# Expert layer of a Flamingo block on one Trainium2 core: scatters written out, a result ring of eight, and sixteen experts per register load

## The chip, the cores and the metric

The kernel runs on one core of a Trainium2 chip. The metric is the device time of one execution in microseconds (us), taken as the median of several runs. Next to the runs there is one profiled execution, whose span (first to last instruction) is cut into the rows quoted below. The engines are named as the profile names them: PE is the matrix engine and PEld its weight loads, DVE the vector engine, ACT the scalar engine, POOL the GpSimd engine, SP the engine that here only issues DMAs. A name with a q behind it (PEq, PEldq, POOLq, SPq) is that engine's sequencer: register instructions, branches and the issuing of DMAs, which are not counted as busy.

## What is computed

Two decoder layers over 32 sequences of 112 tokens (3584 tokens, width 256): each is a gated cross-attention followed by a gated feed-forward part. Only the last part matters for the change, a mixture of 64 experts of which each token takes 8:

```python
aff = xf @ centroids.T
_, idx = jax.lax.top_k(aff + expert_biases, TOP_K)          # TOP_K = 8
w = jax.nn.sigmoid(jnp.take_along_axis(aff, idx, axis=1))
w = w / (jnp.sum(w, axis=-1, keepdims=True) + 1e-08)
cw = jnp.zeros((T, E)).at[jnp.arange(T)[:, None], idx].add(w)
h = jax.nn.silu(jnp.einsum('td,edf->etf', xf, W_up))        # W_up   64 x 256 x 128
y = jnp.einsum('etf,efd->etd', h, W_down)                   # W_down 64 x 128 x 256
routed = jnp.einsum('etd,te->td', y, cw)
```

## The kernel before

`build_kernel` runs six phases one behind the other, each a block of its own with all engines meeting at its end: `setup`, `layer0_phase`, `layer1_phase` (which also routes the tokens: GpSimd scatters each token's row eight times, once per chosen expert, into the buffer `expert_rows`), `tables`, `expert_phase` and `combine_phase` (which reads the eight results of each token and adds them). The change lies in `expert_phase`.

`tables` has cut the rows of all experts into N = 288 tiles of 128 rows, each belonging to one expert, and left in the SBUF tensor `table` two integers per tile: its expert and its first row. `expert_phase` handles the tiles in order on a pipeline over five engines:

- SP (`load`, line 1831) waits until the result eight tiles back is made, reads the tile's first row from `table` into a register, and fetches the tile's rows into one of RB = 8 buffers `xr`.
- PE turns the rows (`turn_rows`, line 1862), multiplies them by the expert's first matrix (`up`, line 1869), turns the hidden values (`turn_hidden`, line 1877) and multiplies by the second matrix (`down`, line 1882). In one step it does `turn_rows` of tile n+2, `down` of n-2, `up` of n+1 and `turn_hidden` of n. The expert's number is in a register (`from_table`, line 1823), which addresses the weights in SBUF. Within a round of TURN = 16 tiles each expert is loaded once, in the step before its first use; at the turn of a round its first step loads the number of tile n-2 anew beside that of n+1.
- DVE copies the turned values out of PSUM (lines 1925, 1932) and turns the row's target number into an integer in `dest` (line 1931).
- ACT applies the silu (line 1949) and scales the result into one of RES = 4 buffers `res` (line 1955), after waiting that the scatter four tiles back has landed.
- POOL waits for the result with a tiny addition (`pool_wait_apart`, line 58, which is line 61 in the rows) and then issues the indirect DMA that scatters the 128 rows of `res` into `expert_results` (line 1848). POOL also waits for its own earlier addition (`carried`), so that the small tensor `spare` isn't overwritten.

All engines run 16 tiles, then a hardware loop of 16 rounds of 16 tiles each, then 16 tiles more (`tiles`, line 1804; PE has its own copy, `round`). So waits inside the loop are against values worked out in registers. There are 18 rounds in all.

Of the kernel before, what the change touches and what calls it, by code (L numbers as in the profile page):

```python
# [6 lines left out]
F32 = mybir.dt.float32  # L7
U32 = mybir.dt.uint32
# [4 lines left out]
P = 128  # L13
# [30 lines left out]
def wait(eng, sem, value):  # L44

    if isinstance(value, int) and value <= 0:
        return
    eng.wait_ge(sem, value)  # L48
# [9 lines left out]
def pool_wait_apart(pool, sem, value, spare, n):  # L58

    wait(pool, sem, value)  # L60
    return pool.tensor_tensor(spare[:, 2 + n:3 + n], spare[:, 0:1], spare[:, 1:2], ALU.add)
# [1711 lines left out]
def expert_phase(nc, t, w, bank, rows_d, results_d, table, wup, wdn):  # L1773
# [4 lines left out]
    D = t["x"].shape[2]  # L1778
# [1 line left out]
    CAP, N = experts_shape(t)  # L1780
    RB = 8
    TURN = 16
    RES = 4
    CC = D // P
    with ExitStack() as es:
        def sem(name):
            return es.enter_context(nc.semaphore(name))
# [8 lines left out]
        res_out = [sem(f"results_out{b}") for b in range(RES)]  # L1796
        x_turned, xT_out, upped, silued = sem("x_turned"), sem("xT_out"), sem("upped"), sem("silued")
        h_turned, hT_out, downed, res_made = sem("h_turned"), sem("hT_out"), sem("downed"), sem("res_made")
        spare_set, carried = sem("spare_set"), sem("carried")
        dest = es.enter_context(nc.sbuf_tensor("dest", [P, RB], U32))  # L1800
        spare = es.enter_context(nc.sbuf_tensor("spare", [P, 2 + RES], F32))
        ident = w["ident"]

        def tiles(body):

            def f(eng):
                for b in range(TURN):
                    body(b, b % RB)
                with eng.Fori(1, N // TURN - 1) as m:
                    for b in range(TURN):  # L1810
                        body(m * TURN + b, b % RB)
                for b in range(TURN):
                    body(N - TURN + b, b % RB)
            return f

        def inside(n):
# [6 lines left out]
        def from_table(engine, n, column, most):  # L1823
            return nc.values_load(table[0:1, bass.ds(n * 2 + column, 1)], engines=(engine,), min_val=0, max_val=most,
                                  skip_runtime_bounds_check_because="the table is made with a minimum against this bound")

        with nc.Block() as block:

            @block.sync
            def _(sp):  # L1830
                def load(n, b):
                    wait(sp, res_made, n - RB + 1)
                    row = from_table(mybir.EngineType.SP, n, 1, E * CAP)
                    sp.dma_start(xr[:, b, :], rows_d[bass.ds(row, P), :]).then_inc(x_in[b], 16)

                tiles(load)(nc.sync)

            @block.gpsimd
            def _(pool):

                nc.gpsimd.memset(spare[:], 0.0).then_inc(spare_set, 1)
                pool.wait_ge(spare_set, 1)

                def body(n, b):

                    wait(pool, carried, n - RES + 1)
                    pool_wait_apart(pool, res_made, n + 1, spare, b % RES).then_inc(carried, 1)
                    nc.gpsimd.indirect_dma_start(results_d, bass.IndirectOffsetOnAxis(ap=dest[:, b:b + 1], axis=0),  # L1848
                                                 res[:, b % RES, :], None, bounds_check=results_d.shape[0] - 1,
                                                 oob_is_err=False).then_inc(res_out[b % RES], 16)  # L1850

                tiles(body)(nc.gpsimd)
                for b in range(RES):
                    pool.wait_ge(res_out[b], 16 * (N // RES))

            @block.tensor
            def _(pe):
                def turn_rows(n, b):

                    pe.wait_ge(x_in[b], passes(n, b, RB) + 16)  # L1860
                    for c in range(CC):
                        mm = pe.transpose(bank[b % 2][:, c * P:(c + 1) * P], xr[:, b, c * P:(c + 1) * P], ident[:])  # L1862
                    mm.then_inc(x_turned, 1)

                def up(n, b, e):

                    pe.wait_ge(xT_out, n + 1)
                    for c in range(CC):
                        mm = pe.matmul(bank[2 + b % 2][:, :P], xrT[:, b % 2, c * P:(c + 1) * P],  # L1869
                                       wup[:, bass.ds(e, 1), c * P:(c + 1) * P].rearrange("p o f -> p (o f)"),  # L1870
                                       start=(c == 0), stop=(c == CC - 1))
                    mm.then_inc(upped, 1)

                def turn_hidden(n, b):

                    pe.wait_ge(silued, n + 1)
                    pe.transpose(bank[4 + b % 2][:, :P], hid[:, b % 2, :], ident[:]).then_inc(h_turned, 1)

                def down(n, b, e):

                    pe.wait_ge(hT_out, n + 1)
                    pe.matmul(bank[6 + b % 2][:, :D], hidT[:, b % 2, :], wdn[:, bass.ds(e, 1), :].rearrange("p o d -> p (o d)"),
                              start=True, stop=True).then_inc(downed, 1)

                def round(base):


                    experts = {}

                    def expert(b):  # L1890
                        if b not in experts:
                            experts[b] = from_table(mybir.EngineType.PE, base + b, 0, E - 1)
                        return experts[b]

                    for b in range(TURN):
                        n = base + b
                        if inside(n + 1):
                            expert(b + 1)
                        if inside(n - 2):
                            expert(b - 2)  # L1900
                        if inside(n + 2):
                            turn_rows(n + 2, (b + 2) % RB)
                        if inside(n - 2):
                            down(n - 2, (b - 2) % RB, expert(b - 2))
                        if inside(n + 1):
                            up(n + 1, (b + 1) % RB, expert(b + 1))
                        turn_hidden(n, b % RB)

                turn_rows(0, 0)
                turn_rows(1, 1)  # L1910
                up(0, 0, from_table(mybir.EngineType.PE, 0, 0, E - 1))
                round(0)
                with nc.tensor.Fori(1, N // TURN - 1) as m:
                    round(m * TURN)
                round(N - TURN)
                for n in (N - 2, N - 1):
                    pe.wait_ge(res_made, n - 1)
                    down(n, n % RB, from_table(mybir.EngineType.PE, n, 0, E - 1))

            @block.vector  # L1920
            def _(dve):
                def keep_xT(n, b):

                    dve.wait_ge(x_turned, n + 1)
                    nc.vector.tensor_copy(xrT[:, b % 2, :], bank[b % 2][:, :D]).then_inc(xT_out, 1)  # L1925

                def keep_hT(n, b):


                    dve.wait_ge(h_turned, n + 1)  # L1930
                    nc.vector.tensor_copy(dest[:, b:b + 1], xr[:, b, D:D + 1])
                    nc.vector.tensor_copy(hidT[:, b % 2, :], bank[4 + b % 2][:, :P]).then_inc(hT_out, 1)

                keep_xT(0, 0)
                keep_xT(1, 1)

                def body(n, b):
                    if inside(n + 2):
                        keep_xT(n + 2, (b + 2) % RB)
                    keep_hT(n, b)  # L1940

                tiles(body)(nc.vector)

            @block.scalar
            def _(act):
                def silu(n, b):

                    act.wait_ge(upped, n + 1)
                    nc.scalar.activation(hid[:, b % 2, :], bank[2 + b % 2][:, :P], ACT.Silu).then_inc(silued, 1)

                def keep_result(n, b):

                    wait(act, res_out[b % RES], passes(n, b, RES))
                    act.wait_ge(downed, n + 1)
                    nc.scalar.activation(res[:, b % RES, :], bank[6 + b % 2][:, :D], ACT.Copy, scale=xr[:, b, D + 1:D + 2]).then_inc(res_made, 1)  # L1955

                silu(0, 0)

                def body(n, b):
                    if inside(n - 2):  # L1960
                        keep_result(n - 2, (b - 2) % RB)
                    if inside(n + 1):
                        silu(n + 1, (b + 1) % RB)

                tiles(body)(nc.scalar)
                keep_result(N - 2, RB - 2)
                keep_result(N - 1, RB - 1)
# [124 lines left out]
```

## Time and profile before

| | us |
|---|---|
| median of 3 runs | 2782.75 |
| lowest and highest run | 2773.04, 2786.19 |
| the profiled execution, its time | 2786.57 |
| the profiled execution, its span | 2784.8 |

The page of the profile gives for each engine its busy time in the span: PE 2416.5 us, DVE 1796.0, ACT 1486.8 and POOL 839.0. The span holds very different stages, so these shares say little about one of them. The expert phase is the stretch from about 2224 to 2640 us; what is read below is read there. A group of the view of one line lists the instructions of that line (duration as min/median/max in nanoseconds), what its engine sat idle for ahead of them, and who waited for them.

### The profile page before, as it was taken

The page shows a single profiled execution, that of the slowest core. Times are in us where ns is not written, and L with a number is a line of the kernel's source. Part 1 is how long each engine was busy: PE and PEld are TensorE (multiplying, and loading weights), DVE is VectorE, ACT ScalarE, POOL GpSimd, SP SyncE. Part 2 cuts the span into 40 slices and gives each one's busy share as a digit, 9 for nine tenths or more (in the row PEclk, how much of TensorE's full clock was granted, in tenths as well). Part 3 has the DMA queues.
Part 4 walks back from the last instruction along what each step waited for, and adds up shares of the span by engine and source line. Part 5 has one row for each costly group of instructions (what it writes and reads, how often), then busy time and mean ns, then how long its engine had stood idle before and what let it go on. Part 6 is the DMA issues. An engine that isn't in the chain of part 4 may idle for free. (4 is left out here: it accounts for less than half of the span.)

```text
span 2784.8 us, 69019 instructions
## 1 busy us (share of the span) xinstructions
PE 2416.5 (87%) x19912; PEld 1833.7 (66%) x19913; DVE 1796.0 (64%) x5655; ACT 1486.8 (53%) x4492; POOL 839.0 (30%) x1334
## 2 busy tenths in 40 slices
PE   4999999999997999999999999999995099999700
PEld 2777777777775676777677767677773088888600
DVE  2777777777772566777766677667774055555478
ACT  1766666666662666566666566665662044444300
POOL 0000000000000033233333233332334078888711
PEclk9999999999997999999999999999997599999955
DMA  3000000000004011111111111111111855555399
GB/s 119 17 24 23 15 23 23 23 23 15 23 15 137 18 41 39 33 42 42 35 42 34 37 42 37 40 39 34 40 31 44 249 169 175 173 180 174 94 271 256
DMA packets 150950, 201.48 MB, mean 72 GB/s; under 512 B 23480, under 2 KB 120138, under 8 KB 147282
## 3 DMA queue, kind: packets, MB, share of 16 engines
q1 hardware_dynamic: 111826, 125.23, 16.0%
q0 software_dynamic: 26112, 59.02, 6.3%
q10 hardware_dynamic: 12928, 16.29, 2.0%
q8 instruction: 32, 0.52, 0.1%
q14 instruction: 52, 0.43, 0.1%
HBM read 118.21 MB, written 90.61 MB: 75 GB/s over the span
## 5 line engine op out<-in xcount | busy, mean ns | idle before, releaser
L1256 ACT ACTIVATE prob<-bank,nmax 112x375 f32<-112x375 f32 x512 | 295.9, 583 | 113.2 <-DVE nmax L1359 110.8
L1848 POOL DMA_INDIRECT expert_results<-res,dest x288 | 286.3, 994 | 50.9 <-issue 36.6
L650 ACT ACTIVATE prob<-bank,nmax 112x375 f32<-112x375 f32 x512 | 291.7, 590 | 14.4 <-DVE nmax L732 7.8
L732 DVE TENSOR_REDUCE nmax<-bank 112x1 f32<-112x375 f32 x512 | 259.7, 539 | 29.5 <-PE bank L486 29.4
L1634 POOL DMA_INDIRECT expert_rows<-rows,ids x256 | 244.7, 956 | 80.2 <-issue 80.1
L1359 DVE TENSOR_REDUCE nmax<-bank 112x1 f32<-112x375 f32 x512 | 255.4, 541 | 20.3 <-PE bank L1073 20.3
L1955 ACT ACTIVATE res<-bank,xr 128x256 f32<-128x256 f32 x288 | 136.4, 473 | 213.7 <-DMA expert_results<-res,dest 133.3
L1609 POOL TENSOR_TENSOR stats<-stats,neg_half 112x1 f32<-112x1 f32 x64 | 35.7, 557 | 662.2 <-DVE stats L1390 662.0
L493 PE MATMUL bank<-ident,prob 112*125 112x112 f32 x1536 | 229.3, 276 | 3.6 <-ACT prob L650 2.9
L899 POOL TENSOR_TENSOR stats<-stats,neg_half 112x1 f32<-112x1 f32 x64 | 35.5, 554 | 649.8 <-DVE stats L762 649.6
L493 PEld LDWEIGHTS bank<-ident,prob 112*125 112x125 f32 x1536 | 205.2, 192 | 26.8 <-issue 9.3
L1143 PE MATMUL bank<-ctxT,wk 128*128 128x375 f32 x512 | 219.5, 512 | 2.6 <-DVE ctxT L1429 1.2
L1080 PEld LDWEIGHTS bank<-ident,prob 112*125 112x125 f32 x1536 | 196.2, 189 | 33.5 <-issue 22.9
L1262 ACT COPY pT<-bank 125x336 f32<-125x336 f32 x512 | 201.5, 451 | 21.9 <-PE bank L1080 20.4
L1080 PE MATMUL bank<-ident,prob 112*125 112x112 f32 x1536 | 209.3, 272 | 0.2 <-ACT pT L1262 0.2
L1073 PE MATMUL bank<-kT,qT 64*112 64x375 f32 x1024 | 194.6, 498 | 2.9 <-ACT prob L1256 2.9
L1862 PE MATMUL bank<-ident,xr 128*128 128x128 f32 x576 | 117.0, 285 | 90.8 <-DMA xr<-expert_rows 69.9
L1151 PE MATMUL bank<-wv,ctxT 128*125 128x512 f32 x384 | 190.9, 606 | 0.9 <-ACT vals L1284 0.7
L1869 PEld LDWEIGHTS bank<-wup,xrT 128*128 128x128 f32 x1152 | 174.9, 192 | 15.1 <-issue 0.4
L1925 DVE COPY xrT<-bank 128x256 f32<-128x256 f32 x288 | 120.6, 419 | 94.4 <-PE bank L1862 89.7
L1869 PE MATMUL bank<-wup,xrT 128*128 x1152 | 176.5, 276 | 0.0
L1106 PE MATMUL bank<-pT,vals 125*64 125x112 f32 x3072 | 175.4, 263 | 0.7 <-DVE oT L1380 0.5
(228 smaller groups left out, 5255.1 us busy)
## 6 DMA issues: line engine op xcount, KB each, us to landing
xr<-expert_rows SPq DMA_DIRECT2D x288, 129.0 KB
got<-expert_results SPq DMA_DIRECT2D x32, 896.0 KB, 12.3
ctxn<-in_ctx_dram SPq DMA_DIRECT2D x64, 187.5 KB
wdn<-in_L_ffn_W_down_dram SPq DMA_DIRECT2D x8, 1024.0 KB, 12.0
x_and_h_in<-stage SPq DMA_DIRECT2D x32, 224.0 KB, 2.3
xt<-x_and_h_in SPq DMA_DIRECT2D x32, 224.0 KB, 2.7
expert_results<-res,dest POOLq DMA_INDIRECT x288
expert_rows<-zeros SPq DMA_DIRECT2D x33, 129.0 KB, 7.2
```

Source lines behind the costliest of these rows:

```text
L493: mm = pe.transpose(pt_bank[n % 2][:KP, c * NQ:(c + 1) * NQ], prob[:, n % RING, c * KP:(c + 1) * KP], ident[:NQ, :NQ])
L650: nc.scalar.activation(prob[:, n % RING, :NK], s_bank[r][:NQ, :NK], ACT.Exp, bias=nmax[:, r:r + 1], accum_out=rsum[:, par, h:h + 1]).then_ ...
L732: nc.vector.tensor_reduce(nmax[:, r:r + 1], s_bank[r][:NQ, :NK], AX, ALU.max, negate=True).then_inc(maxed, 1)
L1073: pe.matmul(s_bank[r][:NQ, :NK], qT[par][rows_of, p, :], kT[par][rows_of, p, :], start=True, stop=True).then_inc(scored, 1)
L1080: mm = pe.transpose(pt_bank[n % 2][:KP, c * NQ:(c + 1) * NQ], prob[:, n % RING, c * KP:(c + 1) * KP], ident[:NQ, :NQ])
L1143: mm = pe.matmul(misc[:, :NK], w["wk1"][:, p * P:(p + 1) * P], ctxT[par][:], start=True, stop=True)
L1256: nc.scalar.activation(prob[:, n % RING, :NK], s_bank[r][:NQ, :NK], ACT.Exp, bias=nmax[:, r:r + 1], accum_out=rsum[:, par, n:n + 1]).then_ ...
L1262: nc.scalar.copy(pT[:, n % PT_RING, :], pt_bank[n % 2][:KP, :KC * NQ]).then_inc(kept_act, 1)
L1359: nc.vector.tensor_reduce(nmax[:, r:r + 1], s_bank[r][:NQ, :NK], AX, ALU.max, negate=True).then_inc(maxed, 1)
L1634: nc.gpsimd.indirect_dma_start(rows_d, bass.IndirectOffsetOnAxis(ap=ids[:, k:k + 1], axis=0), rows[:, k, :], None).then_inc(scattered, 16)
L1848: nc.gpsimd.indirect_dma_start(results_d, bass.IndirectOffsetOnAxis(ap=dest[:, b:b + 1], axis=0), res[:, b % RES, :], None, bounds_check=r ...
L1869: mm = pe.matmul(bank[2 + b % 2][:, :P], xrT[:, b % 2, c * P:(c + 1) * P], wup[:, bass.ds(e, 1), c * P:(c + 1) * P].rearrange("p o f -> p ...
```

## The change

Three things are changed in `expert_phase`, and nothing outside of it. GpSimd's loop is written out: 288 indirect DMAs, each waiting by itself on `res_made` against a constant, without the addition ahead of it and without `carried` and `spare`. The ring of results gets 8 buffers instead of 4, and `dest` 16 columns instead of 8. PE no longer loads one expert's number at a time: at the start of each round one register load fetches the numbers of all tiles that the round uses (19 in a middle round, 18 in the first and the last).

```diff
-    RES = 4
+    RES = 8
+    DEST = 16
...
-                def body(n, b):
-
-                    wait(pool, carried, n - RES + 1)
-                    pool_wait_apart(pool, res_made, n + 1, spare, b % RES).then_inc(carried, 1)
-                    nc.gpsimd.indirect_dma_start(results_d, bass.IndirectOffsetOnAxis(ap=dest[:, b:b + 1], axis=0),
-                                                 res[:, b % RES, :], None, bounds_check=results_d.shape[0] - 1,
-                                                 oob_is_err=False).then_inc(res_out[b % RES], 16)
-
-                tiles(body)(nc.gpsimd)
+                for n in range(N):
+                    pool.wait_ge(res_made, n + 1)
+                    nc.gpsimd.indirect_dma_start(results_d, bass.IndirectOffsetOnAxis(ap=dest[:, n % DEST:n % DEST + 1], axis=0),
+                                                 res[:, n % RES, :], None, bounds_check=results_d.shape[0] - 1,
+                                                 oob_is_err=False).then_inc(res_out[n % RES], 16)
...
-                    def expert(b):
-                        if b not in experts:
-                            experts[b] = from_table(mybir.EngineType.PE, base + b, 0, E - 1)
-                        return experts[b]
-
+                def experts_of(first, count):
+
+                    of = table[0:1, bass.ds(first * 2, 2 * count)].rearrange("o (n k) -> o n k", k=2)[:, :, 0]
+                    _, loaded = nc.values_load_multi_w_load_instructions(
+                        of, engines=(mybir.EngineType.PE,), min_val=0, max_val=E - 1,
+                        skip_runtime_bounds_check_because="the table is made with a minimum against this bound")
+                    return loaded
+
+                def round(base, first, last):
+                    before, behind = 0 if first else 2, 0 if last else 1
+                    loaded = experts_of(base - before, before + TURN + behind)
                     for b in range(TURN):
                         n = base + b
...
-                        if inside(n - 2):
-                            down(n - 2, (b - 2) % RB, expert(b - 2))
-                        if inside(n + 1):
-                            up(n + 1, (b + 1) % RB, expert(b + 1))
+                        if not (first and b < 2):
+                            down(n - 2, (b - 2) % RB, loaded[before + b - 2])
+                        if not (last and b == TURN - 1):
+                            up(n + 1, (b + 1) % RB, loaded[before + b + 1])
                         turn_hidden(n, b % RB)
```

## Rows read from the trace of the kernel before

**Rows 1.** Busy time by stage: expert phase's start, its steady part, its end.

```profile
core 0: us, PE busy (x) PEld busy (x) DVE busy (x) ACT busy (x) POOL busy (x), PEclk, DMA share, GB/s
2224.00:2234.90 10.90, 8.02 (x39) 7.11 (x40) 3.51 (x12) 3.02 (x7) 0.28 (x2) 0.58 0.35 99
2234.90:2637.70 402.80, 370.58 (x2555) 328.29 (x2554) 203.40 (x852) 187.58 (x571) 345.49 (x575) 1.00 0.54 165
```

**Rows 2.** The view of line 1848, the scatters.

```profile
L1848 POOLq MOVE  x288: 29/29/38, 2234.1 to 2634.8; - x144
L1848 POOL DMA_INDIRECT expert_results<-res,dest x288: 989/994/1048, 2234.9 to 2637.7; - x144
```

**Rows 3.** Timeline of POOL: start and duration in us, [idle before <-releaser].

```profile
2245.63 0.99 POOL L1848 DMA_INDIRECT expert_results<-res,dest  x1 [0.54 <-ACT res L1955]
2246.64 0.22 POOL L61 TENSOR_TENSOR spare<-spare 128x1 f32<-128x1 f32 x1
2247.02 0.99 POOL L1848 DMA_INDIRECT expert_results<-res,dest  x1 [0.16 <-issue]
2248.04 0.21 POOL L61 TENSOR_TENSOR spare<-spare 128x1 f32<-128x1 f32 x1
2248.41 0.99 POOL L1848 DMA_INDIRECT expert_results<-res,dest  x1 [0.16 <-issue]
...
2391.74 0.99 POOL L1848 DMA_INDIRECT expert_results<-res,dest  x1 [0.17 <-issue]
2392.76 0.21 POOL L61 TENSOR_TENSOR spare<-spare 128x1 f32<-128x1 f32 x1
2394.46 1.00 POOL L1848 DMA_INDIRECT expert_results<-res,dest  x1 [1.49 <-issue]
```

**Rows 4.** Waits between 2224 and 2645 us: us in total, times, longest.

```profile
ACT res L1955 <- DMA expert_results<-res,dest: 133.3, 164, 2.7
POOL spare L61 <- ACT res L1955: 10.6, 2, 10.0
```

**Rows 5.** Timeline of PE, one undisturbed tile near the start.

```profile
2236.14 0.27 PE L1877 MATMUL bank<-ident,hid 128*128 128x128 f32 x1
2236.25 0.38 PE L1862 MATMUL bank<-ident,xr 128*128 128x128 f32 x2
2237.34 0.27 PE L1877 MATMUL bank<-ident,hid 128*128 128x128 f32 x1
```

**Rows 6.** Timeline of POOL in the earlier phase: scatters without an addition between them.

```profile
2130.90 0.94 POOL L1634 DMA_INDIRECT expert_rows<-rows,ids  x1 [0.30 <-issue]
2132.15 0.94 POOL L1634 DMA_INDIRECT expert_rows<-rows,ids  x1 [0.30 <-issue]
...
2137.13 0.94 POOL L1634 DMA_INDIRECT expert_rows<-rows,ids  x1 [0.30 <-issue]
```

**Rows 7.** Timeline of PE across the turn of a round.

```profile
2295.21 0.27 PE L1877 MATMUL bank<-ident,hid 128*128 128x128 f32 x1
2296.54 0.43 PE L1862 MATMUL bank<-ident,xr 128*128 128x128 f32 x2 [1.05 <-issue]
...
2297.73 0.27 PE L1877 MATMUL bank<-ident,hid 128*128 128x128 f32 x1
2298.34 0.43 PE L1862 MATMUL bank<-ident,xr 128*128 128x128 f32 x2 [0.34 <-issue]
```

**Rows 8.** Register loads and the loop's branch on PE's sequencer: views of lines 1824, 1913.

```profile
L1824 PEldq TENSOR_LOAD <-table x342: 297/305/657, 2227.6 to 2631.9; - x171
L1913 PEldq FUSED_REGOPS  x16: 78/78/88, 2250.7 to 2586.8; - x16
L1913 PEldq ALU_OP  x16: 32/32/32, 2273.3 to 2608.7; - x16
L1913 PEldq COMPARE_BRANCH  x16: 76/208/223, 2273.4 to 2608.8; - x16
```

**Rows 9.** Timeline at the end of the phase.

```profile
2637.66 0.99 POOL L1848 DMA_INDIRECT expert_results<-res,dest  x1 [0.16 <-issue]
2645.92 0.35 SPq L2002 DMA_DIRECT2D got<-expert_results  x1
```

More of the change, by code:

```diff
@@ L1798, in expert_phase @@
         h_turned, hT_out, downed, res_made = sem("h_turned"), sem("hT_out"), sem("downed"), sem("res_made")
-        spare_set, carried = sem("spare_set"), sem("carried")
-        dest = es.enter_context(nc.sbuf_tensor("dest", [P, RB], U32))
-        spare = es.enter_context(nc.sbuf_tensor("spare", [P, 2 + RES], F32))
+        dest = es.enter_context(nc.sbuf_tensor("dest", [P, DEST], U32))
         ident = w["ident"]
@@ L1807, in f @@
                 for b in range(TURN):
-                    body(b, b % RB)
+                    body(b, b)
                 with eng.Fori(1, N // TURN - 1) as m:
                     for b in range(TURN):
-                        body(m * TURN + b, b % RB)
+                        body(m * TURN + b, b)
                 for b in range(TURN):
-                    body(N - TURN + b, b % RB)
+                    body(N - TURN + b, b)
             return f
@@ L1833, in load @@
                     row = from_table(mybir.EngineType.SP, n, 1, E * CAP)
-                    sp.dma_start(xr[:, b, :], rows_d[bass.ds(row, P), :]).then_inc(x_in[b], 16)
+                    sp.dma_start(xr[:, b % RB, :], rows_d[bass.ds(row, P), :]).then_inc(x_in[b % RB], 16)
                 tiles(load)(nc.sync)
@@ L1839, in _ @@
             def _(pool):
-                nc.gpsimd.memset(spare[:], 0.0).then_inc(spare_set, 1)
-                pool.wait_ge(spare_set, 1)
-                def body(n, b):
-                    wait(pool, carried, n - RES + 1)
-                    pool_wait_apart(pool, res_made, n + 1, spare, b % RES).then_inc(carried, 1)
-                    nc.gpsimd.indirect_dma_start(results_d, bass.IndirectOffsetOnAxis(ap=dest[:, b:b + 1], axis=0),
-                                                 res[:, b % RES, :], None, bounds_check=results_d.shape[0] - 1,
-                                                 oob_is_err=False).then_inc(res_out[b % RES], 16)
-                tiles(body)(nc.gpsimd)
+                for n in range(N):
[3 more added lines that the diff above has]
+                                                 oob_is_err=False).then_inc(res_out[n % RES], 16)
                 for b in range(RES):
@@ L1883, in down @@
                               start=True, stop=True).then_inc(downed, 1)
-                def round(base):
-                    experts = {}
-                    def expert(b):
-                        if b not in experts:
-                            experts[b] = from_table(mybir.EngineType.PE, base + b, 0, E - 1)
-                        return experts[b]
+                def experts_of(first, count):
[4 more added lines that the diff above has]
+                    return loaded
@@ L1895, in round @@
+                def round(base, first, last):
+                    before, behind = 0 if first else 2, 0 if last else 1
+                    loaded = experts_of(base - before, before + TURN + behind)
                     for b in range(TURN):
                         n = base + b
-                        if inside(n + 1):
-                            expert(b + 1)
-                        if inside(n - 2):
-                            expert(b - 2)
-                        if inside(n + 2):
+                        if not (last and b >= TURN - 2):
@@ L1902, in round @@
                             turn_rows(n + 2, (b + 2) % RB)
-                        if inside(n - 2):
-                            down(n - 2, (b - 2) % RB, expert(b - 2))
-                        if inside(n + 1):
-                            up(n + 1, (b + 1) % RB, expert(b + 1))
+                        if not (first and b < 2):
+                            down(n - 2, (b - 2) % RB, loaded[before + b - 2])
+                        if not (last and b == TURN - 1):
+                            up(n + 1, (b + 1) % RB, loaded[before + b + 1])
@@ L1907, in round @@
                         turn_hidden(n, b % RB)
+                    return loaded[-2:]
                 turn_rows(0, 0)
                 turn_rows(1, 1)
-                up(0, 0, from_table(mybir.EngineType.PE, 0, 0, E - 1))
-                round(0)
+                up(0, 0, experts_of(0, 2)[0])
+                round(0, True, False)
                 with nc.tensor.Fori(1, N // TURN - 1) as m:
-                    round(m * TURN)
-                round(N - TURN)
+                    round(m * TURN, False, False)
@@ L1916, in _ @@
+                ends = round(N - TURN, False, True)
                 for n in (N - 2, N - 1):
                     pe.wait_ge(res_made, n - 1)
-                    down(n, n % RB, from_table(mybir.EngineType.PE, n, 0, E - 1))
+                    down(n, n % RB, ends[n - N])
             @block.vector
@@ L1930, in keep_hT @@
                     dve.wait_ge(h_turned, n + 1)
-                    nc.vector.tensor_copy(dest[:, b:b + 1], xr[:, b, D:D + 1])
+                    nc.vector.tensor_copy(dest[:, b:b + 1], xr[:, b % RB, D:D + 1])
                     nc.vector.tensor_copy(hidT[:, b % 2, :], bank[4 + b % 2][:, :P]).then_inc(hT_out, 1)
@@ L1938, in body @@
                     if inside(n + 2):
-                        keep_xT(n + 2, (b + 2) % RB)
+                        keep_xT(n + 2, b)
                     keep_hT(n, b)
@@ L1954, in keep_result @@
                     act.wait_ge(downed, n + 1)
-                    nc.scalar.activation(res[:, b % RES, :], bank[6 + b % 2][:, :D], ACT.Copy, scale=xr[:, b, D + 1:D + 2]).then_inc(res_made, 1)
+                    nc.scalar.activation(res[:, b % RES, :], bank[6 + b % 2][:, :D], ACT.Copy, scale=xr[:, b % RB, D + 1:D + 2]).then_inc(res_made, 1)
                 silu(0, 0)
```

## The prediction

> **What bounds the kernel now.** The change touches one stage, so I read that stage alone. First the busy time by stage [rows 1]: between the first scatter (2234.90 us) and the last (2637.70), POOL has 345 of 403 us busy and PE 371. PE's number is inflated, since its matmuls overlap, so I ask next which engine keeps a constant beat. POOL does [rows 3]: 0.99 us for a scatter, 0.02 to the small addition, 0.21 for that, 0.16 to the next scatter, together 1.39 us, whether a round turns or not. From the first scatter to the last [rows 1, 2, 9] there are 402.75 us and 287 steps, so 1.403 each: 287 x 1.39 = 398.9, and 3.8 of hiccups, namely two stalls of 2.71 - 1.39 = 1.32 us (one of the two is in [rows 3], the scatter at 2394.46) and 1.1 us near the start. The third view is who waits for whom [rows 4]: ACT waits 133.3 us in all for scatters to land before it may reuse one of the four result buffers, while POOL waited for ACT but twice, 10.0 of its 10.6 us before the first result. So the beat of the stage is GpSimd's, and the others are held back through the full ring. PE left alone takes 2237.34 - 2236.14 = 1.20 to 1.21 us for a tile [rows 5], I take 1.205; that is the next bound. The clock is not in question: 1.00 granted in this stretch, the 2.4 GHz level [rows 1].
>
> **The change, part by part. 1, the scatters.** 288 additions of 0.21 go, with the gaps on both sides; in place of 0.02 + 0.21 + 0.16 = 0.39 between two scatters stands whatever POOL needs from one indirect DMA to the next. No scatter of before follows a scatter directly in this stage. The bounds are 0.16, the gap after an addition [rows 3], and 0.54, the gap in the first line of [rows 3], where the wait had only just been met. The nearest row is of the earlier phase, where eight scatters stand back to back without an addition [rows 6]: 0.94 us each, 0.30 to 0.31 between them, (2137.13 - 2130.90) / 5 = 1.246 from start to start, so the gap is 0.305. I take that, because it is the same kind of instruction behind the same kind. A scatter of this stage then steps at 0.994 [rows 2] + 0.305 = 1.30 us, a round of 16 at 20.8 instead of 16 x 1.403 = 22.45. The first instruction on POOL that waits is now the DMA itself; queued behind it are only later scatters, so nobody else is held. The register move of 29 ns per scatter [rows 2] ran ahead on POOL's sequencer and should do so still. The loop on POOL goes, and gives nothing, since turns of a round cost its beat nothing.
>
> The sum for POOL: 287 x 1.30 = 372.8, the two stalls kept at 2.6, and 2.3 us for the start (twice the 1.1 of now, because POOL has less of a backlog there to live on): 377.7 against 402.75, a gain of 25.0.
>
> **2, the ring of eight** moves no instruction. It lets ACT and PE run up to four results further ahead. While POOL sets the beat this is worth nothing on average; it covers hiccups, and it keeps silu from being late. Its price is none: SP's loads wait for `res_made` as before, and `dest` with 16 columns follows the longer ring.
>
> **3, the register loads.** PE's sequencer has 342 loads of one value each, 305 ns [rows 8]; 19 loads remain, 18 of them at the start of a round. A load in the middle of a round lies ahead of its use beside running matmuls and mostly costs nothing. At the turn it is bare: from `turn_hidden` at 2295.21 to the next matmul at 2296.54 are 1.33 us where 0.11 is usual, so 1.22 are lost [rows 7, 5]; 0.61 of that is two loads, 0.61 the branch, register work and the late silu [rows 8]. The tile after it loses 0.61 - 0.11 = 0.50 more [rows 7], with a load in it; that goes. So PE's round will be 16 x 1.205 + 0.61 + T = 19.9 + T, with T the time of one load of 19 values. **No row shows such a load.** Lower bound: one value's, 0.305. Upper: 19 times it, 5.80. I take one whole load plus 18 register operations of 32 ns, the ALU_OP of [rows 8], since I hold it likelier that the values come with one request than that each makes its own: T = 0.305 + 0.58 = 0.88. That choice is the weak point of the forecast. It gives PE 20.8 a round, level with POOL's 20.8. POOL stays the bound up to T = 20.8 - 19.9 = 0.9; up to T = 22.45 - 19.9 = 2.55 the kernel still gains, that is up to (2.55 - 0.305) / 18 = 125 ns for each further value. As two engines at the same pace disturb each other I take off 2 us of the gain, and stay with **23 us**.
>
> **4, start and end.** The first scatter comes without the addition, some 0.2 us sooner, and a memset goes that is off the path. At the end the last scatter starts at 2637.66 and the next phase reads at 2645.92 [rows 9]; that wait for landing stays. Nothing outside the stage moves.
>
> **Against which time.** The profiled execution took 2786.57 us (span 2784.8), so it would be 2763.6 after; the median of the runs is 3.8 us lower, so 2782.75 - 23 = 2760. The runs differ by 13 us among themselves, and about 0.5%, some 14 us, is what a measurement of this kernel can tell from no change.
>
> **The rivals.**
>
> A2, POOL's gap is the short one. If the dispatch after a scatter needs 0.16 as after an addition, POOL steps at 1.154, 18.5 a round, and PE is the bound: with T at its lower bound 20.2 a round, a gain of 18 x (22.45 - 20.2) = 40 us, so 2742. Against it stand the 0.30 gaps of [rows 6], constant over the whole phase.
>
> C, the step is off by as much as it gains. Either the DMA that waits on itself starts as late as the addition and its gaps took (0.39), which keeps 1.39 and so 22.2 a round, or T lies near 2.55 and PE takes over GpSimd's old pace. Both give 2783, within 10 us to either side; a wait that costs the 0.54 of [rows 3] each time would give 1.53 x 16 = 24.5 a round, and then +37. For it: every addition had only 0.16 behind it, so the wait was never on the DMA. Against it: in a full ring the semaphore has long been met.
>
> B, the slower one: **each value makes its own trip.** A load of one value takes 305 ns on a sequencer whose plain register instructions take 32 to 78 [rows 8], so at least 227 of it are the trip to SBUF and back. If the sequencer waits for each trip before it starts the next, T = 0.078 + 19 x 0.227 = 4.4 us, bare at every turn since no matmul of the next round may be issued before it. PE's round is then 24.3, and POOL and all others wait: 18 x (24.3 - 22.45) = +33, so 2816; if the sequencer reaches the turn 0.5 us before PE runs dry, +24. It decides from 125 ns a value on, which is half of the trip. The rows can't rule it out: for it, that even a lone load is mostly trip; against it, that the instruction takes all values in one and nothing shows that trips don't overlap. The Trainium skill speaks for B ("Runtime: NRT & Kernel Launch", Instruction fetch mechanics): a register load costs some 200 ns per register even in bulk; by that T would be an estimated 3.8 us and the time 2805. The same skill has a sentence the other way ("DMA: Bandwidth & Descriptors", Latency and other measured facts): a load has a floor of some 600 ns, and compilers take four values at once to spread it. The single load of 305 ns here is under that floor and over the 200, so neither figure is shown by this trace.
>
> **How the numbers follow.** The forecast (POOL and PE level, a gain of 14 to 30) gets 0.49; A2 0.06; C 0.18; B 0.27. So faster 0.55, same 0.18, slower 0.27. The likeliest case alone lies between 2752 and 2769. The range for 8 in 10 leaves out most of A2 below and the far part of B (T toward 5.8, +58) above: 2745 to 2816.
>
> **What would show it.** Right: scatters 1.30 us apart, start to start, without an addition between them; one load on PEldq per round of 0.6 to 1.2 us; PE's gap at a turn near 1.5 us and no second gap in the next tile; ACT still waiting for landings. Wrong by B: that load 2.8 us or more, a PE gap as long at each of the 17 turns, the long POOL waits for ACT behind it. Wrong by C: POOL's gap at 0.39 or more between scatters with the ring full. Wrong by A2: gaps under 0.2 and PE without holes save at the turns.

## The result, and the profile after

The changed kernel is slower: a median of 2856.79 us over 9 runs against 2783.01 over 10 runs of the kernel before, ratio 1.0266, 95% interval 1.0246 to 1.0286. The forecast was 2760 and the range ended at 2816; the measured time lies beyond it, further out on the side of rival B than B itself.

The profiled execution has a span of 2866.1 us, 81.3 more than before. From the first to the last scatter it takes 2715.2 - 2242.4 = 472.9 us where it took 402.8 [rows 1], so 70.1 of the 81.3 lie there. The first scatter comes 14.0 us after the phase's first row load, before it was 10.3: another 3.7. The remaining 7.5 are outside the stage (the phases ahead take 3.8 longer, those behind 3.7); over all profiles of this study the stretch behind the last scatter, whose code no kernel changes, took between 132 and 151 us, so single profiles are compared by the stretch between the scatters. 70.1 + 3.7 = 73.8 agrees with the difference of the medians, 2856.79 - 2783.01 = 73.8.

First the busy time by stage of the kernel after, for that stretch and for the 14 us ahead of the turn of a round and the 7 us across it (columns as in [rows 1]):

```profile
2242.40:2715.30 472.90, 387.67 (x2560) 362.43 (x2559) 198.70 (x854) 193.23 (x571) 281.23 (x288) 0.89 0.46 141
2405.00:2419.00 14.00, 11.52 (x87) 10.82 (x85) 6.69 (x30) 6.61 (x20) 10.65 (x12) 1.00 0.64 199
2419.00:2426.00 7.00, 4.48 (x17) 4.11 (x18) 1.20 (x4) 1.23 (x3) 1.25 (x2) 0.56 0.13 46
```

Two things are new beside [rows 1]. POOL has gone from 345 to 281 us busy in a stretch that is 70 us longer, so it is no longer the one that keeps the beat. And the column PEclk says 0.89 where it said 1.00: within a round the clock stands at the 2.4 GHz level, across the turn mostly at the 1.2 GHz level.

The register load's own line and that of the scatters (the views of lines 1879 and 1841 of the kernel after, which answer to [rows 8] and [rows 2]), and POOL's wait for results (us in total, times, longest; it answers to [rows 4]):

```profile
L1879 PEldq TENSOR_LOAD <-table x19: 718/5030/5532, 2231.4 to 2685.4; - x19
L1841 POOL DMA_INDIRECT expert_results<-res,dest x288: 976/980/1052, 2242.4 to 2715.2; - x144
...
POOL expert_results L1841 <- ACT res L1943: 224.9, 134, 80.8
```

A load of 19 values takes 5.03 us, not 0.88. The 224.9 us of POOL's wait can't be set against the 10.6 of [rows 4] as they stand: 80.8 of them lie ahead of the first result, where the kernel before waited for its first result too, and each of the others holds the 0.30 us that POOL takes between two scatters in any case. What POOL lost by waiting is told by its step: the stretch is 472.9 - 287 x 1.284 = 104 us longer than its scatters one behind the other. For the kernel before the same difference is 3.8 us.

PE across the turn (timeline, columns as in [rows 5]); it answers to [rows 7]:

```profile
2416.25 0.27 PE L1868 MATMUL bank<-ident,hid 128*128 128x128 f32 x1
2421.52 0.68 PE L1853 MATMUL bank<-ident,xr 128*128 128x128 f32 x2 [5.00 <-issue]
2422.00 1.06 PE L1873 MATMUL bank<-wdn,hidT 128*128 x2
...
2423.71 0.42 PE L1868 MATMUL bank<-ident,hid 128*128 128x128 f32 x1
...
2426.05 0.42 PE L1868 MATMUL bank<-ident,hid 128*128 128x128 f32 x1
```

From `turn_hidden` at 2416.25 to the next matmul are 5.27 us where 0.11 is usual. Then the same four steps that took 1.09 us from 2236.25 to 2237.34 [rows 5] take 2421.52 to 2423.71, that is 2.19, and the next tile 2.34 instead of 1.205: the same matmuls at half the pace, under a granted clock of 0.56 over these 7 us. So the hole costs 5.16 and the slow clock behind it 1.10 + 1.13 and some 0.3 in the third tile. The register load of this turn took 5.30 us and ended 0.15 us before the next matmul; so the hole is the load. Over all rounds the medians of the steps are 7.23 us for the tile with the turn in it, 2.35 and 1.50 for the two behind, 1.205 to 1.21 for the thirteen others: a round of 16 tiles takes 26.7 instead of 22.4 (means of the middle rounds).

POOL at the same place, which answers to [rows 3]:

```profile
2417.01 0.98 POOL L1841 DMA_INDIRECT expert_results<-res,dest  x1 [0.30 <-issue]
2418.30 0.98 POOL L1841 DMA_INDIRECT expert_results<-res,dest  x1 [0.30 <-issue]
2424.36 0.98 POOL L1841 DMA_INDIRECT expert_results<-res,dest  x1 [5.08 <-ACT res L1943]
```

Inside a round the scatters stand 2418.30 - 2417.01 = 1.29 us apart with 0.30 between them, as forecast from [rows 6]. At the turn POOL has used up its backlog and waits.

### The profile page after: what moved, and what is told of

The parts are those of the page before. It is cut to its first block and busy times, and to the rows that moved or that the text cites. A ratio compares the mean times of both kernels' runs of the same rounds, so it can differ in the third digit from the quotient of the medians.

```text
span 2866.1 us, 67737 instructions
## 1 busy us (share of the span) xinstructions
PE 2434.5 (85%) x19912; PEld 1868.2 (65%) x19913; DVE 1791.7 (63%) x5655; ACT 1494.7 (52%) x4492; POOL 775.7 (27%) x1045
## 5 line engine op out<-in xcount | busy, mean ns | idle before, releaser
L1841 POOL DMA_INDIRECT expert_results<-res,dest x288 | 282.2, 980 | 272.5 <-ACT res L1943 224.9
L1853 PE MATMUL bank<-ident,xr 128*128 128x128 f32 x576 | 123.2, 299 | 153.4 <-issue 83.5
L1860 PEld LDWEIGHTS bank<-wup,xrT 128*128 128x128 f32 x1152 | 190.9, 208 | 20.0 <-issue 0.6
L1860 PE MATMUL bank<-wup,xrT 128*128 x1152 | 190.0, 291 | 0.2 <-issue 0.2
L1873 PE MATMUL bank<-wdn,hidT 128*128 x576 | 189.6, 414 | 0.0
```

## The experiments

### Which part of the change makes the loss

Theory 1: all of the loss is the long register load, and the rest of the change gains what the forecast said. Theory 2: the written-out scatters, with six times the code on POOL's queue and the wait on the DMA itself, carry a part of it. Four kernels take the parts one at a time.

**e1_scatters_ring8**: scatters written out and the ring of eight, with the single register loads of before.

```diff
-                    loaded = experts_of(base - before, before + TURN + behind)
...
+                    def expert(b):
+                        if b not in experts:
+                            experts[b] = from_table(mybir.EngineType.PE, base + b, 0, E - 1)
+                        return experts[b]
```

> Keeps the written-out scatters, the ring of eight and dest of 16; the register loads are those of before, one value each. Theory 1 (the whole loss is the long register load, the rest of the change gains as forecast): scatters 1.28 us apart inside a round, PE's round 16 x 1.205 + about 1.7 at the turn = 21.0 us, no drop of the clock inside the stage; 18 x (22.4 - 21.0) = 25 us faster than before, 2758, ratio 0.991. Theory 2 (the written-out scatters carry part of the loss, by code fetched or by waits on the DMA itself): at or above 2783, ratio 1.00 or more.

Measured: 2755.84 us, ratio 0.9888 (0.9850 to 0.9927). The timeline of POOL and the view by stage of this kernel:

```profile
2421.07 0.98 POOL L1841 DMA_INDIRECT expert_results<-res,dest  x1 [0.30 <-issue]
2422.36 0.98 POOL L1841 DMA_INDIRECT expert_results<-res,dest  x1 [0.30 <-ACT res L1945]
...
2239.30:2616.90 377.60, 357.50 (x2556) 326.79 (x2555) 199.79 (x852) 191.21 (x571) 281.17 (x287) 1.00 0.59 176
```

The scatters step at 1.284 us, at a turn they come at most 0.5 us late where the kernel after waits 5, and the stretch takes 377.6 us. Theory 1 is right on this part. The sum for POOL in the prediction was 377.7, but its terms were not these: 287 x 1.284 is 368.5, and the other 9.1 us are two stalls and some waits. The two stalls, at the 114th and the 220th scatter, make 4.4; these scatters begin 3.4 us after their results are made, where one that waits for its result begins 0.8 us after, so they are not waits for PE, and the prediction had kept them at 2.6. The waits near the start and at the turns make 4.7, because PE with 20.9 us a round is now a little slower than POOL with 16 x 1.284 = 20.55.

**e1_load_alone**: the kernel before with the load of 19 values and nothing else changed (the PE part of the diff alone).

> Before with the one register load per round and nothing else changed. Theory 1: PE sets the beat at 26.8 us a round, scatters with their addition at 1.39 wait for it, so the time is that of the changed kernel, 2857, ratio 1.026 (1.022 to 1.030). Theory 2: the load carries a part only, ratio 1.005 to 1.018.

Measured: 2876.23 us, ratio 1.0306 (1.0258 to 1.0354). The load alone makes all of the loss, and a little more, just above the 1.030 that I had allowed. With POOL's slower step and the ring of four ACT waits for landings again (77.0 us, against none in the kernel after), and the tile with the turn takes 7.67 us instead of 7.23. That is 17 x 0.44 = 7.5 of the some 11 us by which the ratios differ; that the late results delay the turn is my reading, and what makes the rest was not followed up.

**e1_scatters_ring4** (`RES = 4` in e1_scatters_ring8) and **e1_ring_only** (`RES = 8` and `DEST = 16` with the looped scatters and their additions, single loads):

> As e1_scatters_ring8 but with four result buffers. If the ring is only a cushion: 2760 to 2768, some 3 to 8 us behind the ring of eight, with ACT still waiting over 100 us for landings. If the ring matters at the shorter step (four buffers are 5.1 us, and a scatter needs its 0.98 us and some 2 to 3 to land): 2770 to 2783, most of the gain gone.

> Before with a ring of eight (and dest of 16 columns, which it needs); scatters in the loop with their addition, single loads. Theory 1: POOL keeps its step of 1.39 us and so the time, 2780 (2776 to 2785), ratio 0.999; ACT's waits for landings shrink because PE runs ahead first, and the late tiles after a turn vanish without any gain.

Measured: 2765.31 us, ratio 0.9931 (0.9908 to 0.9954), and 2779.56 us, ratio 0.9976 (0.9955 to 0.9997). The written-out scatters carry 0.7% by themselves. In the second kernel POOL keeps its step of 1.39 us and the stretch takes 398.9 us where 402.8 stood: the ring takes out hiccups, which is all that it can do while POOL sets the beat. ACT's waits for landings shrank as expected, from 133.3 to 93.8 us, but the late tiles behind a turn did not vanish: the three steps from the turn on are 2.29, 1.58 and 1.45 us where they were 2.31, 1.54 and 1.45. Beside the shorter step it is worth 382.7 - 377.6 = 5 us of the stretch: with four buffers ACT still waits 32.6 us for landings, not the 100 that I had expected, since PE and no longer POOL is the slower one there.

### What the load's time goes by

**e2_halves** and **e2_fours**: the same 19 values in two loads (11 and 8) and in four (7, 4, 4 and 4).

```diff
-                    loaded = experts_of(base - before, before + TURN + behind)
+                    loaded = list(experts_of(base - before, before + 8 + 1))
                     for b in range(TURN):
                         n = base + b
+                        if b and b % 8 == 0:
+                            more = min(8, TURN + behind - b - 1)
+                            loaded += experts_of(n + 1, more)
```

> The changed kernel with the load of a round cut in two: 11 values at the turn, 8 more ahead of the ninth tile; the number of values is the same. If the time of a load goes by its values (0.265 us each, 5.03 us for 19) and the rest of the loss by round is the clock that falls in a hole of 6 us: loads of 2.9 and 2.1 us, holes too short for the clock to fall, PE's round 26.8 - 1.4 = 25.2 us (24.8 to 25.6), time 2828. If the clock falls in holes of 3 us too: 26.5, time 2852. If a load had a large fixed part, two loads would cost nearly twice one: over 2880.

> The changed kernel with the load of a round in four pieces: 7 values at the turn, 4 ahead of every fourth tile. By the values alone: loads of 1.86 and 1.06 us; the three inside the round begin some 0.5 us before PE runs dry, so PE's round is 19.3 + 1.9 + 1.0 + 3 x 0.6 = 24.0 us, time 2807 (2795 to 2815). If short loads inside a round hide wholly as single ones do: 22.2, time 2775.

Measured: 2820.36 us, ratio 1.0128 (1.0111 to 1.0145), and 2795.20 us, ratio 1.0030 (1.0016 to 1.0043). For e2_halves, the view of the loads' line (duration min/median/max in ns over all its sizes), the view by stage from the second round on, and PE's two holes of a round:

```profile
L1879 PEldq TENSOR_LOAD <-table x37: 719/2233/3190, 2234.3 to 2655.1; - x37
...
2270.00:2670.70 400.70, 331.22 (x2406) 308.59 (x2404) 185.67 (x803) 179.49 (x537) 264.80 (x271) 1.00 0.52 156
...
2432.02 0.43 PE L1853 MATMUL bank<-ident,xr 128*128 128x128 f32 x2 [2.89 <-issue]
...
2443.30 0.43 PE L1853 MATMUL bank<-ident,xr 128*128 128x128 f32 x2 [1.37 <-issue]
```

The medians by size in the middle rounds are 0.305 us for one value [rows 8], 1.18 for four, 2.09 for seven, 2.18 for eight, 2.98 for eleven, 5.03 for nineteen: 0.26 to 0.30 us for each value, with next to nothing in common to all. (Ahead of the first round two values take 0.72, and the 18 of the first and the last round of the kernel after 4.05 and 4.28, so 0.36 and 0.23 to 0.24 each.) Taking several values of this table in one instruction saves next to nothing. What pieces do save is cover: the load of eight inside the round has cost the tile 1.59 us of its 2.18, the fours 0.6 of 1.18 each, so some 0.6 us of a load lie beside work that PE still has. Single loads of 0.305 fit into that, which agrees with their costing nothing inside a round. And in e2_halves the tiles behind a hole are not slow (1.21 us), with PEclk 1.00 from the second round on: 2.99 + 1.59 + 19.28 = 23.9, as measured. Both rounds came out shorter than I had expected (23.9 us for 24.8 to 25.6, and 23.1 for 24.0).

The granted clock did not hold behind every short hole. It fell to 0.50 behind one turn of 17 in e2_halves, the first, and behind three of e2_fours, whose holes at the turn are near 2.0 us: those three rounds took 24.8 to 24.9 us. Behind the holes of near 5 us of the kernel after it fell at all 17.

**e2_packed**: the table in two planes, so that the values of a load lie side by side. **e4_packed_aligned**: the same with two words of padding ahead.

```diff
-                    of = table[0:1, bass.ds(first * 2, 2 * count)].rearrange("o (n k) -> o n k", k=2)[:, :, 0]
+                    of = table[0:1, bass.ds(first + 2, count)]      # e2_packed: first
...
```

> The changed kernel with the table laid out in two planes, so that the 19 expert numbers of a load lie side by side in SBUF instead of in every second word. If each value makes a trip of its own: still 5.0 us a load, 2857 (plus 1 to 5 us for writing the table in single words). If it is the stride that keeps the values from coming together: loads under 1.5 us, time 2755 to 2775.

> As e2_packed (expert numbers side by side), with two words of padding ahead, so that the loads of the middle rounds begin at a multiple of 64 bytes from the start of the table and that of the first round no longer does. In e2_packed the one load that began at such a place took 1.38 us for 18 values, all others 4.3 to 5.4. If the start of the run of words decides: middle loads 1.2 to 1.6 us, the first one back at 4 or more, PE's round about 21.7 us, time 2768 (2755 to 2780), the clock not falling. If that one load was quick for another reason (its address is a constant and not in a register, or no DMA ran beside it): middle loads still 5, time 2855.

Measured: 2855.11 us, ratio 1.0247 (1.0230 to 1.0264), and 2784.09 us, ratio 0.9983 (0.9966 to 1.0001). The views of the loads' line, e2_packed first (all of its loads, then the two ahead of its middle rounds), then e4_packed_aligned with its view by stage:

```profile
L1880 PEldq TENSOR_LOAD <-table x19: 732/5068/5393, 2239.7 to 2692.7; - x19
...
L1880 PEldq TENSOR_LOAD <-table x2: 732/1054/1376, 2239.7 to 2240.8; - x2
```

```profile
L1880 PEldq TENSOR_LOAD <-table x19: 725/2229/4067, 2236.5 to 2616.0; - x19
...
2247.10:2641.90 394.80, 356.96 (x2556) 333.56 (x2555) 196.69 (x852) 191.68 (x571) 281.15 (x288) 0.98 0.59 169
```

Lying side by side alone changes nothing. But the load of the first round of e2_packed, the only one of its length that begins at the table's start, took 1.38 us for 18 values, and with the padding, by which every middle load begins at a multiple of 16 words, the middle loads fall to 2.23 us (1.94 to 2.54) and the first one, now two words past such a place, rises to 4.07. So for these long loads the place decides, not the constant address nor the quiet DMAs; and it takes both, since the first load of the kernel after, in every second word from the table's start, took 4.05. A load of two values from the table's start is not quicker than elsewhere (0.73 us). I had expected 1.2 to 1.6 us and 2768; the direction was right, the size not. And the clock, which was not to fall, fell behind four of the 17 turns (0.98 over the stretch): their rounds took 23.3 to 23.4 us, the others 21.3 to 22.4. Loads that began 2 and 14 words past a multiple of 16 were slow; finer steps were not tried, so a multiple of 4 or 8 words would explain the runs as well. Why these loads are quick stays open: if 16 values came in one trip and the others alone, a nineteenth value would add 0.27 us to the 1.61 that 18 take in the last round, and not 0.62. Even so it is no gain over single loads, which PE covers.

### What the clock costs

**e4_kept_warm**: six matmuls of 512 columns ahead of each load, into a PSUM bank that is free at that point.

```diff
+                    if not first:
+                        for k in range(6):
+                            pe.matmul(bank[0][:], ident[:], wdn[:, 0:2, :].rearrange("p e d -> p (e d)"), start=True, stop=True)
                     loaded = experts_of(base - before, before + TURN + behind)
```

> The changed kernel with six matmuls of 512 columns (0.85 us each at the full clock, results unused) put ahead of each round's load but the first, so that PE has 5.1 us of work while its sequencer loads. If the clock that falls in the hole costs the rest of the round's loss beside the load (26.8 = 19.3 + 5.0 + 2.4): the clock stays at 1.00, the matmuls run beside the load, a round takes 24.7 us, time 2821 (2812 to 2832). If the clock costs nothing or PE's queue takes in only one or two matmuls ahead: the six add to the round, 27 to 32 us, time 2860 to 2950.

Measured: 2827.76 us, ratio 1.0145 (1.0114 to 1.0175), 29 us under the kernel after although it does more (33 by the stretches, 440.1 and 472.9). The timeline of PE at a turn, and the view by stage:

```profile
2435.87 5.32 PE L1888 MATMUL bank<-wdn,ident 128*128 128x512 f32 x12
2441.02 0.42 PE L1853 MATMUL bank<-ident,xr 128*128 128x128 f32 x2
...
2442.21 0.27 PE L1868 MATMUL bank<-ident,hid 128*128 128x128 f32 x1
...
2247.60:2687.70 440.10, 435.57 (x2760) 364.96 (x2758) 196.96 (x852) 191.17 (x571) 281.16 (x287) 1.00 0.51 151
```

The added work fills the hole from 2435.87 to 2441.02 and the load (4.95 us, median) runs beside it; behind it the tile takes 2442.21 - 2441.02 = 1.19 us to `turn_hidden`, where the kernel after took 2.19; the clock stays at 1.00. A round takes 24.8 us instead of 26.7, so holding the clock gave back 1.9 us a round, some 32 in all. That is a little less than the slow tiles cost (1.10 + 1.13 + 0.3 = 2.5 at the turn shown), in part since the added work adds 5.15 us to the tile and the hole in its place was 4.94 (median). The Trainium skill ("TensorE: Matmul & The Clock Gate", HAM oscillation) describes a kernel in which PE is left idle between bursts and comes back at half its clock each time. The kernel after agrees, with 5.16 us of idling and two tiles at 2.19 and 2.34 us behind it; the shorter holes of the section above were followed by slow tiles only now and then.

### A version that beats both

**e3_turn32** (run again as e4_turn32 beside e4_turn16, which is e1_scatters_ring8 again): `TURN = 32` in e1_scatters_ring8, so half as many turns.

> e1_scatters_ring8 with rounds of 32 tiles on all engines, so half the turns; single loads. If the turn of 1.7 us is all that keeps PE behind POOL's 1.284 us: POOL sets the beat, 16 tiles in 20.55 us instead of 20.9, 6 us less, 2750. If a loop body twice as long is fetched anew at each of its 8 turns: as much or more than that is lost again, 2756 to 2775.

> e1_scatters_ring8 once more, beside e4_turn32 on the same chip: 2756, ratio 0.989.

> e3_turn32 once more, beside e4_turn16 on the same chip. If the halved turns are worth the 6 us between PE's 20.9 and POOL's 20.55 us a round: 5 to 6 us under e4_turn16. If the turns were already covered by the ring of eight: the same within 2 us.

Measured: 2750.65 us, ratio 0.9880 (0.9860 to 0.9899), and in the second pair 2756.57 (0.9903, 0.9878 to 0.9929) beside 2763.79 (0.9917, 0.9896 to 0.9938). The profiles have the stretch at 371.6 and 373.3 us beside 377.5: a gain of 4 to 6 us, as PE's 20.9 against POOL's 20.55 us a round had promised. The medians of the second pair, 7.2 us apart, agree but don't show it, since the intervals overlap; both are clearly faster than the kernel before.

## Why the prediction was wrong

**The view of the kernel before** was right: POOL's step of 1.39 us set the beat. Taking it to 1.284 took 25.2 us off the stretch (402.8 to 377.6 in e1_scatters_ring8), where part 1 had put 25.0. That the two agree so closely is in part luck: the step came out 4.3 us better over the stretch than 287 x 1.30, the waits and stalls 4.2 us worse than the 4.9 put down for them. By the runs of that kernel the gain was 31 us in one set and 23 in the other.

**Part 1, the scatters:** right, by the row that was nearest in kind. The gap between two scatters is 0.30 as in [rows 6]; neither bound (0.16, 0.54) came about, and so neither A2 nor the half of C that has the scatters start late. The scatter itself is 0.980 instead of 0.994.

**Part 2, the ring:** I had it at nothing; it is worth 5 us beside the short step and some 4 in hiccups without it.

**Part 3, the load, is where it failed.** T was put at 0.88 us between bounds of 0.305 and 5.80, by the thought that the values come with one request. It is 5.03: each value costs nearly a whole load. With that PE's round is far over POOL's, POOL runs out of results at every turn, and the gain of part 1 is never seen. I had called it the weak point and had the two rows side by side that should have warned: a single load of 305 ns on a sequencer whose other instructions take 32 to 78 is nearly all trip. The rest of the sum is about right: by the prediction the kernel breaks even at T = 2.55, and e4_packed_aligned with 2.23 is at 0.998 of the kernel before. The Trainium skill's sentence ("Runtime: NRT & Kernel Launch", Instruction fetch mechanics) that a register load costs about 200 ns per register even in bulk was nearer than my own choice (0.265 here, from SBUF). The Trainium skill's other sentence ("DMA: Bandwidth & Descriptors", Latency and other measured facts), a floor of some 600 ns that the compiler unrolls fourfold to spread, is not what this table shows (0.305 us for one value, 1.18 for four).

**Rival B had the mechanism, but its price was short in two places.** The three signs named for it came: a load of over 2.8 us, a hole as long at each of the 17 turns, POOL's long waits behind it. Its T of 4.4 is 5.03 by the row; that the sequencer waits for one trip before the next is B's explanation, and the runs show only that the time goes by the values. And the clock is missing from the sum altogether: "the clock is not in question" was read from the kernel before, whose PE has no such holes, and was taken over for the kernel after, where the fall costs some 2 us a round (1.9 given back in e4_kept_warm). Without it even T = 5.80 gives 2783 + 58 = 2841, still short of 2857. In the other direction, the 0.61 us beside the load at the turn is gone: over all turns the hole is 4.94 and the load 5.03 (medians). With the ring of four (e1_load_alone) the hole is 0.17 longer than the load, so the ring has a part in that. With the measured terms B's own sum comes out: 19.28 + 5.16 + 1.10 + 1.13 + 0.3 = 27.0 for the turn shown, 26.7 over all, so 17 x (26.7 - 22.4) = 73.

**The range** ended at B's middle value and left out the far part of B, T toward 5.8. That upper bound by the rows was but some 15% above the 5.03 that came.

**Part 4, start:** the first scatter comes 3.7 us later and not 0.2 sooner, since the first round's load of 18 values (4.05 us) stands ahead of the first tiles. In e2_packed, where that load took 1.38 us, the first scatter comes 10.8 us after the first row load instead of 14.0.

## What to carry to other kernels

In this table a register load from SBUF was priced by its values, not by its instructions (0.26 to 0.30 us each): leave single loads spread where the sequencer runs ahead of running work, and don't gather them at a place where nothing runs beside them. When the price of a gathered operation isn't in the trace, a lone one shows how much of it is trip; if it is nearly all trip, count the trips. And a hole in PE's work is to be priced with the tiles behind it: behind 5 us they ran at half the clock at every turn, behind 1.3 to 3.1 us at a few.

## What the runs showed of the hardware that was not expected

- A register load of 18 or 19 side-by-side words that begins at a multiple of 16 words from the table's start took 1.38 us (18 values, at the start), 1.61 (18, at the end) and 2.23 (19); two or fourteen words past such a place 4.07 to 5.4. Two words took 0.73 at either place.
- PE's sequencer took in six matmuls of 512 columns, twelve rows in the trace, ahead of its register load and went on to the load without being held: 5.1 us of work ran beside a load of 4.95 (median).
- The granted clock fell behind all 17 holes of near 5 us in the kernel after, and behind 1, 3 and 4 of the 17 shorter holes at a turn, 1.3 to 3.1 us, of e2_halves, e2_fours and e4_packed_aligned.
- Behind an addition POOL begins an indirect DMA after 0.16 us, behind another indirect DMA after 0.30: the addition that was taken out cost 0.39 - 0.30 = 0.09 us a tile and not the 0.39 of its own length and gaps.
